# Cross attention of a perceiver layer: sums in four blocks instead of six, six exponential tiles held, maximum items in other steps

**Trace summary.** How to read it: one execution, slowest core, us unless ns; L and a number is a source line. 1 busy time by engine, 2 the same in 40 slices (tenths; PEclk the granted TensorE clock), 3 DMA queues, 4 the chain that set the end, 5 groups by cost and what they waited for, 6 DMA issues and landing times. The chain is left out here.

```text
span 1613.1 us, 26195 instructions
## 1 busy us (share of the span) xinstructions
PE 1432.4 (89%) x10361; PEld 694.8 (43%) x10361; DVE 1062.5 (66%) x2094; ACT 726.4 (45%) x872; POOL 562.7 (35%) x449
## 2 busy tenths in 40 slices
PE   4687776598999999999999999999999885989798
PEld 3455445233333333333333333333333452566557
DVE  8667878677866666566566576576565047577574
ACT  1445543244455555555555555545554321333334
POOL 5213216233564434434434335335342023314130
PEclk9989888699999999999999999999999897999999
DMA  7000000031021121022022021121120000000000
GB/s 127 1 1 1 0 0 22 29 79 44 25 54 36 33 54 46 23 55 51 18 55 50 25 55 44 29 51 44 29 50 8 21 8 7 1 1 14 7 1 14
DMA packets 75780, 48.84 MB, mean 30 GB/s; under 512 B 39432, under 2 KB 66704, under 8 KB 75664
## 3 DMA queue, kind: packets, MB, share of 16 engines
q1 hardware_dynamic: 73776, 47.23, 12.2%
q10 hardware_dynamic: 1888, 0.01, 0.1%
HBM read 30.04 MB, written 1.18 MB: 19 GB/s over the span
## 5 line engine op out<-in xcount | busy, mean ns | idle before, releaser
L1426 ACT ACTIVATE cross_expd<-banks 128x1024 f32<-128x1024 f32 x384 | 386.7, 1023 | 411.5 <-PE banks L1494 409.8
L1511 PE MATMUL banks<-cross_expd,keys 128*64 128x512 f32 (+1 forms) x1664 | 399.5, 603 | 6.8 <-ACT cross_expd L1426 1.0
L1494 PE MATMUL banks<-ahead_q,ahead_ctx_T 64*128 64x512 f16 x3072 | 388.2, 378 | 4.0 <-DMA ahead_q<-ahead_max_rows 2.0
L1106 DVE TENSOR_REDUCE ahead_part_max<-banks 128x1 f32<-128x512 f32 x256 | 175.7, 686 | 195.2 <-PE banks L1053 194.0
L1494 PEld LDWEIGHTS banks<-ahead_q,ahead_ctx_T 64*128 64x128 f16 x3072 | 152.7, 94 | 154.0 <-DMA ahead_q<-ahead_max_rows 27.5
L1511 PEld LDWEIGHTS banks<-cross_expd,keys 128*64 128x64 f32 (+1 forms) x1664 | 106.8, 136 | 184.7 <-issue 151.1
L1107 DVE TENSOR_REDUCE ahead_part_max<-banks 128x1 f32<-128x512 f32 x256 | 174.1, 680 | 0.0
L957 POOL TENSOR_TENSOR keys<-keys,context_mean 128x832 f32<-128x832 f32 x32 | 50.6, 1581 | 343.7 <-DVE context_mean L990 343.6
L1053 PE MATMUL banks<-ahead_ctx_T,ahead_q 64*128 64x512 f16 (+1 forms) x1024 | 151.6, 331 | 15.8 <-DVE ahead_part_max L1107 11.2
L966 POOL TENSOR_TENSOR context_rstd<-context_var,minus_half 128x13 f32<-128x13 f32 x32 | 77.7, 2427 | 171.9 <-DVE context_var L996 171.8
L1053 PEld LDWEIGHTS banks<-ahead_ctx_T,ahead_q 64*128 64x128 f16 x1024 | 42.6, 94 | 209.7 <-DVE ahead_part_max L1107 102.3
(11 more groups left out here) (255 smaller groups left out, 2011.4 us busy)
## 6 DMA issues: line engine op xcount, KB each, us to landing
ahead_q<-keys SPq DMA_DIRECT2D x120, 128.0 KB, 2.4
keys<-in_ctx SPq DMA_DIRECT2D x32, 384.0 KB
keys<-inverse_rows SPq DMA_DIRECT2D x64, 128.0 KB, 3.0
prep_x<-in_x SPq DMA_DIRECT2D x4, 256.0 KB, 4.3
li_a<-in_L_xattn_a_li_w SPq DMA_DIRECT2D x4, 256.0 KB, 4.2
ahead_q<-ahead_max_rows SPq DMA_DIRECT2D x64, 2.0 KB
attended<-in_L_ffn_expert_w SPq DMA_DIRECT2D x1, 1024.0 KB, 6.9
inverse_den<-attended SPq DMA_DIRECT2D x64, 2.0 KB, 2.0
```

What stands on the lines that cost most here:

```text
L1106: reduce(part_max[:, k, 0:1], bank, AX.X, ALU.max).then_inc(done, 1)
L1426: act.activation(expd[:, e:e + 2, 512 * (j % 2):512 * (j % 2) + 512], two, ACT.Exp, scale=SCORE_SCALE / QUERY_SCALE).then_inc(exp_done, 1)
L1494: last = nc.tensor.matmul(ps[:, SCORE + 2 * k + r, :], ctx_T[rows, slot_of(i), at:at + P], q[rows, slot_of(i), 512 * half:512 * half + 512 ...
L1511: last = nc.tensor.matmul(ps[CY * half:CY * half + CY, SUM, :], ctx_n[0:m, slot_of(i), j, :], expd[0:m, k, 512 * half:512 * half + 512], s ...
```

**Old kernel.**

| what | value |
|---|---|
| time, median of 3 | 1613.53 us (1612.11 to 1614.77) |
| the profiled execution | 1614.86 us, span 1613.1 us |
| TensorE busy | 1432.4 us (89%) |
| VectorE busy | 1062.5 us (66%) |
| ScalarE busy | 726.4 us (45%) |
| GpSimd busy | 562.7 us (35%) |
| TensorE busy from 700 to 1000 us | 296.05 of 300 us, granted clock 1.00 |
| a sum block of three tiles, start at 801.41 us | next instruction group starts at 804.14 us |
| a maximum item's two reductions (L1106, L1107) | 686 and 680 ns mean |

**Reference program.**

```python
# one transformer layer; x (32, 64, 128) fp32, ctx_512 (32, 1601, 64) fp32
x = x + xattn(layernorm(x), ctx_512)       # causal self attention, MLP, then cross attention, MLP
x = x + attn(layernorm(x))
x = x + ffn(layernorm(x))                  # ternary weights, 8 experts and a shared one

# the cross attention of xattn: 16 heads of 32, 64 queries, 1601 keys per batch element
xn, yn = ln(x, lnx_g, lnx_b), ln(ctx, lny_g, lny_b)
q = einsum('bsc,hcd->bhsd', xn, wq)
k = einsum('btc,hcd->bhtd', yn, wk)
v = einsum('btc,hcd->bhtd', yn, wv)
a = softmax(einsum('bhsd,bhtd->bhst', q, k) * D ** (-0.5), axis=-1)
o = einsum('bhst,bhtd->bhsd', a, v)
```

**Patch.** The tile sums stand in four blocks (four tiles behind steps 4 and 8, two behind step 10, three behind step 12) instead of six. Six exponential tiles are held instead of four, in three pairs that go round through all elements; the waits of ScalarE follow. The twelve score items have other steps: even elements had them early in steps 0, 2, 4, 6, 8, 9, 10 and late in 2, 4, 6, 8, 10, and have them early in 0, 2, 3, 4, 6, 7, 8, 9, 10 and late in 4, 8, 10; odd elements had 0, 1, 2, 4, 6, 8, 10 with the same late ones, and have 0, 1, 2, 4, 5, 6, 8, 9, 10. In even elements the rest items move from steps 3 and 7 to steps 1 and 5. The SBUF for the larger `expd` comes from weights of the self attention that move into its scope, and four small tiles become parts of one.

```diff
--- before.py
+++ after.py
@@ -98,8 +98,8 @@
         w["row"] = sb("row", [P, len(rows), C])
         w["row_of"] = {"L0_" + n: i for i, n in enumerate(rows)}
         w["qkvz_b"] = sb("qkvz_b", [P, 4, C])
-        w["li2"] = {n: sb(f"li2_{n}", [P, FF]) for n in ("a1", "a2")}
-        w["li3"] = {n: sb(f"li3_{n}", [P, FT, C]) for n in ("a1", "a2")}
+        w["li2"] = {"a2": sb("li2_a2", [P, FF])}
+        w["li3"] = {"a2": sb("li3_a2", [P, FT, C])}
         w["query_fold"] = sb("query_fold", [P, H, 2, CY])
         w["value_fold"] = sb("value_fold", [P, H // 2, C])
         w["qkvz"] = sb("qkvz", [P, 4, C])
@@ -108,7 +108,6 @@
         w["before"] = sb("before", [P, P])
         w["prev"] = sb("prev", [P, P])
         w["next"] = sb("next", [P, P])
-        w["later"] = sb("later", [P, S])
         w["t1T"] = sb("t1T", [P, 2 * NX, P], F16)
         w["t2T"] = sb("t2T", [P, 2 * NX, P])
         w["s1"] = sb("s1", [P, 2 * NX])
@@ -128,6 +127,9 @@
 
             w["a1"] = {n: sb(f"a1_{n}", [P, H, D], F32, scope) for n in ("wq", "wk", "wv")}
             w["a1"]["li1"] = sb("a1_li1", [P, 4, C], F32, scope)
+            w["li2"]["a1"] = sb("li2_a1", [P, FF], F32, scope)
+            w["li3"]["a1"] = sb("li3_a1", [P, FT, C], F32, scope)
+            w["later"] = sb("later", [P, S], F32, scope)
 
             w["values"] = sb("values", [P, GB, H // 2, 2, D], F32, scope)
             with ExitStack() as inner:
@@ -1147,8 +1149,8 @@
 
 
     RING, SCORE, SUM = 4, 0, 7
-    HELD = 4
-    SUMS_AFTER = {2: (0, 1), 4: (2, 3), 6: (4, 5), 8: (6, 7), 10: (8, 9), 12: (10, 11, 12)}
+    HELD = 6
+    SUMS_AFTER = {4: (0, 1, 2, 3), 8: (4, 5, 6, 7), 10: (8, 9), 12: (10, 11, 12)}
     with ExitStack() as ctx:
         sem = lambda n: ctx.enter_context(nc.semaphore("c_" + n))
         context = w["context"]
@@ -1170,8 +1172,9 @@
         w1 = room[:, 0:NX * FE].rearrange("p (k c) -> p k c", c=C)
         w2 = room[:, NX * FE:2 * NX * FE].rearrange("p (e f) -> p e f", f=FE)
         low = room[:, 2 * NX * FE:3 * NX * FE].bitcast(F16)
-        half1, neg1 = sb("half1", [P, 2 * NX]), sb("neg1", [P, 2 * NX])
-        half2, neg2 = sb("half2", [P, NX]), sb("neg2", [P, NX])
+        bounds = sb("bounds", [P, 6 * NX])
+        half1, neg1 = bounds[:, 0:2 * NX], bounds[:, 2 * NX:4 * NX]
+        half2, neg2 = bounds[:, 4 * NX:5 * NX], bounds[:, 5 * NX:]
         ffn_in, limits, compared, ternary = sem("ffn_in"), sem("limits"), sem("compared"), sem("ternary")
         low1 = low[:, 0:NX * FE].rearrange("p (k c) -> p k c", c=C)
         low2 = low[:, NX * FE:].rearrange("p (e f) -> p e f", f=FE)
@@ -1190,12 +1193,12 @@
             before, behind = [[] for _ in range(TJ)], [[] for _ in range(TJ)]
             if ahead1:
                 at = iter(score)
-                for j in (0, 1, 2, 4, 6, 8, 10) if i % 2 else (0, 2, 4, 6, 8, 9, 10):
+                for j in (0, 1, 2, 4, 5, 6, 8, 9, 10) if i % 2 else (0, 2, 3, 4, 6, 7, 8, 9, 10):
                     before[j].append(next(at))
-                    if j in (2, 4, 6, 8, 10):
+                    if j in (4, 8, 10):
                         behind[j].append(next(at))
-                before[3] += rest[:1]
-                before[7] += rest[1:]
+                before[3 if i % 2 else 1] += rest[:1]
+                before[7 if i % 2 else 5] += rest[1:]
                 before[12] += rows
             if ahead2:
                 if i % 2 == 0:
@@ -1226,8 +1229,14 @@
         def slot_of(x):
             return x % HB
 
-        def held(i, tile):
-            return (tile + 2 * (i % 2)) % HELD
+        def held(x, tile):
+
+            return 2 * ((x * (PAIRS + 1) + tile // 2) % (HELD // 2)) + tile % 2
+
+        def sums_before(x, j):
+
+            t = min(j, TJ - 1) // 2 - HELD // 2
+            return x * TJ + 2 * t + 2 if t >= 0 else (x - 1) * TJ + min(2 * (t + PAIRS + 1) + 2, TJ)
 
         with nc.Block() as block:
             @block.sync
@@ -1273,7 +1282,8 @@
                     for i in range(HB):
 
                         if not (last and i >= HB - 2):
-                            pool.wait_ge(summed, (g * HB + i) * TJ + HELD)
+                            if g or i:
+                                pool.wait_ge(summed, (g * HB + i) * TJ)
                             context.normalise(pool, g * HB + (i + 2), slot_of(i + 2))
                             context.split(pool, g * HB + (i + 2), slot_of(i + 2))
                         if g or i:
@@ -1408,7 +1418,7 @@
 
                 def sums_out(x):
 
-                    act.wait_ge(summed, x * TJ + (TJ + HELD))
+                    act.wait_ge(summed, x * TJ + TJ)
                     act.copy(w["attended"][:, bass.ds(x, 1), :].rearrange("p o n -> p (o n)"), ps[:, SUM, :]).then_inc(sum_out, 1)
 
                 def one_pass(g, last):
@@ -1418,15 +1428,16 @@
                         for j, (early, late) in enumerate(schedule(i, last)):
                             t = x * TJ + j
                             act.wait_ge(scored, t + 1)
-                            act.wait_ge(summed, x * TJ + (3 if j < 2 else 2 * (j // 2) + 2 if j < TJ - 1 else TJ))
+                            if sums_before(x, j) > 0:
+                                act.wait_ge(summed, sums_before(x, j))
                             k = (i * TJ + j) % 2
                             two = ps[:, SCORE + 2 * k:SCORE + 2 * k + 2, :]
                             if j < TJ - 1:
-                                e = held(i, j - j % 2)
+                                e = held(x, j - j % 2)
                                 act.activation(expd[:, e:e + 2, 512 * (j % 2):512 * (j % 2) + 512], two,
                                                ACT.Exp, scale=SCORE_SCALE / QUERY_SCALE).then_inc(exp_done, 1)
                             else:
-                                act.activation(expd[0:TLAST, held(i, j), :], two[0:TLAST, :, :].rearrange("p k n -> p (k n)"),
+                                act.activation(expd[0:TLAST, held(x, j), :], two[0:TLAST, :, :].rearrange("p k n -> p (k n)"),
                                                ACT.Exp, scale=SCORE_SCALE / QUERY_SCALE).then_inc(exp_done, 1)
                             for item in early + late:
                                 n = ring.take(item)
@@ -1446,8 +1457,6 @@
 
             @block.tensor
             def _(pe):
-                pe.sem_inc(summed, HELD)
-
                 def put(ring, item, x, slot):
                     n = ring.take(item)
                     bank = ps[:, RING + n % 3, :]
@@ -1502,7 +1511,7 @@
 
                 def tile_sum(x, i, j):
                     m = P if j < TJ - 1 else TLAST
-                    k = held(i, j)
+                    k = held(x, j)
                     pe.wait_ge(exp_done, x * TJ + (j - j % 2 + 4 if j < TJ - 1 else j + 3))
                     if j == 0:
                         pe.wait_ge(sum_out, x + 1)
```

**Predicted.** TensorE was taken as the bound where the change acts; 1613.5 - 15 - 5 + 36 + 6 gave 1635 us, lowered to a forecast of 1631 us, 8 times in 10 between 1610 and 1642.

**Outcome.** Change in run time: +2.1%.

| | before | after |
|---|---|---|
| time, median | 1612.82 us | 1647.01 us |
| ratio, 95% interval | | 1.0212 (1.0187 to 1.0237) |
| profiled span | 1613.1 us | 1645.1 us |
| TensorE busy | 1432.4 us (89%) | 1427.6 us (87%) |
| VectorE busy | 1062.5 us (66%) | 1055.0 us (64%) |

A forecast was written before the change was run, and what follows sets the result against it.

The forecast's parts named there:

- Bound: From 700 to 1000 us TensorE works 296 of 300 us, so saved turns and stalls there count.
- The saving: Two of six sum blocks per element go: 0.24 us for each of 64 blocks, 15 us.
- The two big stalls: In 15 even elements TensorE stalls 1.2 us for the means and as long for the variances: 36 us.
- the sum's terms: 1613.5 us, less 15 for blocks and 5 for old waits, plus 36 in even and 6 in odd elements: 1635.
- The shading: 1635 us lowered to 1631, since some waits may be shorter than a fully occupied VectorE gives.
- the close pitch of items: In odd elements, VectorE's 1.20 us against TensorE's 1.10 costs 0.1 us in four more places, 6 us.
- TensorE's old waits: Of 11 us TensorE idles ahead of L1053 for VectorE, most behind the old late items, 5 us goes.
- The larger store of exponential tiles: ScalarE has room; the larger store removes no wait that TensorE sees.

**Why the prediction named the cause and undersized the loss.**

**The main cause.** Merging the sums took away the sum blocks behind steps 2 and 6 of every batch element. They were not only two block starts. In each, TensorE worked 1.87 us without putting a maximum item (scores of the next element, in PSUM banks that VectorE has to reduce). VectorE used that time to read the item before the block to its end, and so it had room for its extra work there, the means behind step 2 or the variances behind step 6, 1.1 us each. Without the two blocks TensorE reaches the maximum item of step 4 (or 8) in even batch elements while VectorE is still behind, and the ring of three PSUM banks lets it put no long item before the first reduction of the item before. With the six blocks put back and all else of the change kept, the kernel took 1610.63 us, ratio 0.9966 to before, where the change stands at 1.0212. That difference of 2.5%, some 40 us, is what merging costs here, net of its own saving.

**Bound.** The prediction said that TensorE is the bound and that each stall there counts in full. That held: TensorE's busy time fell by 5 us, the span grew by 32.

**The saving.** It said 0.24 us for each block merged away, 15 us in all. Odd elements show it without stalls: 28.63 us with six blocks, 28.12 with four, 0.255 us for each block. The Trainium skill says on the page "TensorEngine Tiling (Array Packing)", section Key Properties, that changing the tiling mode drains the engine. These traces agree that a change from the scores' row halves (64 rows by 128 columns) to the sums' column halves and back has a price, 0.255 us for both ways; they do not tell a drain from another cost.

**The two big stalls.** It said that even elements would stall 1.2 us in step 4, for the means, and as long in step 8, for the variances. (Its own terms, 2.4 us needed less 1.1 us filled, give 1.3.) Measured: the items of steps 4 and 8 start 2.11 and 2.10 us after their scores instead of 0.87, so 1.24 and 1.23 us. Moving the means alone to the long sum block of step 4 gave back 1.5% (1624.16 us, ratio 1.0066); moving means and variances there gave 1618.82 us, ratio 1.0016.

**The step that failed** is the sum of the other waits in even elements. Besides the two big stalls it put down nothing there, reached 1635 us, with 22 us of loss, and was then shaded down to 1631, with 1642 as the upper end; the measured time was 1647.01. The 13 even elements from 4 to 28 lost 39 us where the sum's terms for them give 25.
- The shading was wrong: the stalls were not shorter than a fully occupied VectorE gives, since VectorE was fully occupied (its rows follow each other without a gap from the item of step 2 to the first reduction of that of step 3). That is 4 us.
- The smaller waits in even elements were left out. The prediction priced the close pitch of items (1.20 us for one item on VectorE, 1.10 on TensorE) in odd elements alone. In even ones the item of step 3 came 0.20 us late (1.07 us after its scores, not 0.87) and that of step 7 0.44 us late (1.31): 0.64 us, about 10 us over 15 elements.
- The means' input was taken as being there. In four even elements (16, 20, 24 and 28) VectorE waited for the context's transfer, 0.74 to 1.11 us, and the idle time ahead of the item of step 4 grew from 1.07 to 1.95, 2.28, 2.21 and 1.91 us. Before, VectorE waited for this transfer in one even element only, 0.17 us; with the six blocks put back in one too, 0.16 us. Why it landed later with four blocks stays open. In two of the four elements the next block of four tiles took 5.35 us instead of 3.65, with the granted clock at a mean of 0.65 and 0.68 in the 3 us in which they begin. All this is 7 us.
- The first four elements, in which VectorE also works on the ternary weights, took 5 us more, where the sum's terms for them give 3 to 4.
- Odd elements hid a part of the miss, by luck. Over 13 of them they gained 11 us where the sum had some 5: the close pitch of items, 6 us in the sum, cost nothing that the trace shows. The 5 us taken off for TensorE's old waits was about right in size. These were waits of 0.2 to 0.7 us ahead of the item of step 4 in 12 of the 13, 4 us in all, and in each of these elements VectorE had itself stood 0.3 to 0.9 us for the context's transfer ahead of the means. After the change VectorE still stands there in 11 of the 13, and TensorE no longer waits.

As a check of these terms, the periods of the elements before and after: the 13 even elements from 4 to 28 take 39 us more, the 13 odd ones from 5 to 29 take 11 us less, the first four 5 us more, the rest 1 us less: 32 us, the difference of the two spans. (The cross attention's first element starts at 317 us of the span before, not at about 400.)

**What was not the cause.** The new places of the maximum items: under six blocks they cost nothing (even elements 30.66 us, as before the change), and with four blocks and the items put back in their old places the kernel took 1726.63 us. The larger store of exponential tiles is not it either: the kernel with six blocks has it as well, and its even elements take the same 30.66 us. TensorE's idle time ahead of the tile sums for ScalarE's exponentials was 1.0 us in the kernel before and is 1.0 us in that one. How much of that kernel's 0.3% comes from the store and how much from the items was not tried.

**What to carry to other kernels.**

A block of work on the bound engine that needs nothing of a second engine is that one's time to catch up; before merging two such blocks, write down what the second engine does meanwhile, the fixed extras (here 1.1 us of means) before the average load. VectorE was busy 64% of the time and still stalled TensorE, because three banks hold too little work ahead to bridge a stretch of three close items and an extra; a larger ring was not tried. Work that is moved into the long block has its own followers: the variances, moved behind the means, waited for GpSimd and held the ring anew.

**What the runs showed of the hardware.**

The granted clock of TensorE fell inside the sums after some of its stalls. The stretches of the kernel after (busy time of each engine, then PEclk) around the first block of 5.35 us, which followed a stall of 1.95 us:

```profile
826.00:829.00 3.00, 1.23 (x10) 0.38 (x10) 2.19 (x4) 2.02 (x2) 0.33 (x1) 1.00 0.01 0
829.00:832.00 3.00, 2.83 (x10) 1.02 (x12) 1.98 (x5) 0.00 (x0) 2.82 (x2) 0.65 0.05 1
832.00:835.00 3.00, 3.00 (x14) 0.74 (x12) 0.00 (x0) 0.00 (x0) 0.00 (x0) 0.78 0.33 87
835.00:838.00 3.00, 3.00 (x42) 1.82 (x38) 1.71 (x4) 1.61 (x2) 0.00 (x0) 1.00 0.00 1
```

A mean of 0.65 and then 0.78 is time at 1.2 GHz mixed with time at 2.4; the level was back at full by 835 us, and the block had lost 1.7 us. It did not come with every such stall: in the same run one of 2.28 us was followed by a block of 3.65 us. With the means moved, a block of 5.09 us stood behind a stall of 1.07 us. The Trainium skill, "TensorE: Matmul & The Clock Gate", section "HAM oscillation — how this bites in real kernels", tells of a kernel whose waits for transfers bring TensorE back to the lower rate, so that the next matmuls start slow. These rows agree in that the clock was at full in the stretch with most of the stall and low in the block behind it; here TensorE waited for VectorE, and the two slow blocks cost 3.4 us of the 32.
